# Key-value sums of a global attention: fp32 products with a ones column in place of fp16 parts, the feature squares shared with GpSimd

### What does this kernel compute?

```python
def _layernorm(t, w, b):
    mean = t.mean(-1, keepdims=True)
    std = jnp.std(t, axis=-1, ddof=1, keepdims=True)
    return w * ((t - mean) / (std + EPS)) + b
...
qkv = xf @ qkv_w.T + qkv_b
qkv = qkv.reshape(B, N, HEADS, 3 * HEADC).transpose(0, 2, 1, 3)
q, k, v = jnp.split(qkv, 3, axis=-1)
k = _layernorm(k, kln_w, kln_b)
v = _layernorm(v, vln_w, vln_b)
kv = jnp.einsum('bhnd,bhne->bhde', k, v) / N
av = jnp.einsum('bhnd,bhde->bhne', q, kv)
...
x = x + _L2_conv_ref(_ln_c(x), ...)
```

### What was edited?

Keys and values stay in fp32. Each tile of the arena is 260 columns wide instead of 256, and column 256 is set to one, so that a product of 129 columns gives the sum of k v and of k. The sum of v is taken by a product with 32 columns of ones, four tiles side by side in the partitions of one bank; one more product adds the four. The tiles are taken in five groups (8, 8, 8, 4, 4), in the order 0, 1, 3, 4, 2. GpSimd squares groups 0 and 1 and adds up the groups of four for 0, 1 and 2 in two steps; ScalarE squares 2, 3 and 4, and VectorE reduces 3 and 4. The lower bound of the variance is a bias of the first logarithm. The preparation of the later kernel moves from the start of this stage to the stage of the first convolution, where GpSimd no longer zeroes the padding partitions (the convolution's products run over 96 partitions), and its scratch moves in memory. A wait of the next stage's copies on the fp16 parts goes away with them.

```diff
         def conv1_gpsimd(pool):
             pool.wait_ge(sem("x_ready"), 2 * NCH)
-            pool.wait_ge(sem("c_zero"), 1)
-            for t in shifted1 + [kb1]:
-                nc.gpsimd.memset(t[3 * C:4 * C, :], 0.0).then_inc(sem("c_pad"), 1)
-            pool.wait_ge(sem("c_pad"), B + 1)
+            conv3_prepare(pool)
             for j in range(NCH):
...
+        KVW = 2 * P + 4
+        kvs = arena[:, 0:NT * KVW].rearrange("p (t c) -> p t c", t=NT)
         ksq = [dft_sb[:, 5120 + 2048 * i:5120 + 2048 * (i + 1)] for i in range(2)]
-        kvh, kvl = (A[2 + i].bitcast(F16).rearrange("p (t c) -> p t c", t=NT) for i in range(2))
+        k_add = arena[:, NT * KVW:NT * KVW + 1024]
         std = dft_sb[:, 0:2 * S // L2D]
         m_w, m_b = dft_sb[:, 2048:2112], dft_sb[:, 2112:2176]
         kvw, kvb = dft_sb[:, 2176:2432], dft_sb[:, 2432:2688]
-        t1, t2, kvm, rT, tT = (dft_sb[:, 2700 + 128 * i:2700 + 128 * (i + 1)] for i in range(5))
+        t1, t2, kvm, rT, tT, v_sum = (dft_sb[:, 2700 + 128 * i:2700 + 128 * (i + 1)] for i in range(6))
         skc, cv, hb = cols(1), cols(1), cols(1)
         h1 = [dft_sb[:, 4096 + i * CH:4096 + (i + 1) * CH] for i in range(2)]
         dtmp = [dft_sb[:, 5120 + i * CH:5120 + (i + 1) * CH] for i in range(2)]
-        NP2 = NT // 2
-        GRP = 4
-        NG2 = NP2 // GRP
+        GROUPS = ((0, 2), (2, 2), (4, 2), (6, 1), (7, 1))
+        ORDER = (0, 1, 3, 4, 2)
+
+        def group(g):
+
+            return slice(4 * GROUPS[g][0], 4 * (GROUPS[g][0] + GROUPS[g][1]))
+
+        def std_of(g):
+
+            return std[:, 64 * group(g).start:64 * group(g).stop]
 
         def gal_tensor(pe):
...
-            pe.wait_ge(sem("d_ev"), NP2)
-            pe.wait_ge(sem("ones16"), 1)
-            for t in range(NT):
-                g = t // (2 * GRP)
-                if t % (2 * GRP) == 0:
-                    pe.wait_ge(sem("d_lo"), g + 1) if g < NG2 - 1 else pe.wait_ge(sem("d_lo3"), 1)
-                first, last = t == 0, t == NT - 1
-                k, v, kl, vl = kvh[:, t, 0:P], kvh[:, t, P:2 * P], kvl[:, t, 0:P], kvl[:, t, P:2 * P]
-                nc.tensor.matmul(bank[4][:, 0:P], k, v, start=first, stop=False)
-                nc.tensor.matmul(bank[4][:, 0:P], k, vl, start=False, stop=False)
-                nc.tensor.matmul(bank[6][:, 0:1], k, ones16[:, 0:1], start=first, stop=False)
-                nc.tensor.matmul(bank[4][:, 0:P], kl, v, start=False, stop=last)
-                nc.tensor.matmul(bank[6][:, 0:1], kl, ones16[:, 0:1], start=False, stop=last)
-                nc.tensor.matmul(bank[5][:, 0:P], ones16, v, start=first, stop=False)
-                mm = nc.tensor.matmul(bank[5][:, 0:P], ones16, vl, start=False, stop=last)
+            pe.wait_ge(sem("d_one"), 1)
+            for i, g in enumerate(ORDER):
+                pe.wait_ge(sem("d_kh"), i + 1)
+                for t in range(group(g).start, group(g).stop):
+                    nc.tensor.matmul(bank[4][:, 0:P + 1], kvs[:, t, 0:P], kvs[:, t, P:2 * P + 1], start=(t == 0), stop=(t == group(2).stop - 1))
+                for t in range(group(g).start, group(g).stop):
+                    q = slice(t % 4 * C, (t % 4 + 1) * C)
+                    mm = nc.tensor.matmul(bank[5][q, 0:P], ones[:, 0:C], kvs[:, t, P:2 * P], start=(t < 4), stop=(group(2).stop - 4 <= t < group(2).stop))
             mm.then_inc(sem("d_sum"), 1)
+            pe.wait_ge(sem("d_vs"), 1)
+            nc.tensor.matmul(bank[6][:, 0:P], ones[:, :], v_sum, start=True, stop=True).then_inc(sem("d_vb"), 1)
             pe.wait_ge(sem("d_kvm"), 1)
...
         def gal_scalar(act):
-            size = 2 * P * 2 * GRP
-            n = size // L2D
-
             def square(g):
-                act.wait_ge(sem("d_ev"), GRP * (g + 1))
-                if g >= 2:
-                    act.wait_ge(sem("d_red"), g - 1)
-                nc.scalar.activation(ksq[g % 2], arena[:, g * size:(g + 1) * size], ACT.Square).then_inc(sem("d_sq"), 1)
+                act.wait_ge(sem("d_ev"), 2 * (GROUPS[g][0] + GROUPS[g][1]))
+                if g == 2:
+                    act.wait_ge(sem("d_padd"), 2)
+                elif g == 3:
+                    act.wait_ge(sem("d_padd"), 4)
+                n = group(g).stop - group(g).start
+                to = ksq[g % 2][:, 0:n * 2 * P] if g < 4 else ksq[1][:, 4 * 2 * P:8 * 2 * P]
+                nc.scalar.activation(to.rearrange("p (t c) -> p t c", t=n), kvs[:, group(g), 0:2 * P], ACT.Square).then_inc(sem("d_sq"), 1)
 
             def inverse(g):
 
-                s = std[:, g * n:(g + 1) * n]
-                act.wait_ge(sem("d_var"), g + 1)
-                nc.scalar.activation(s, s, ACT.Ln).then_inc(sem("d_std"), 1)
-                act.wait_ge(sem("d_std"), 4 * g + 1)
+                s, done = std_of(g), 4 * ORDER.index(g)
+                act.wait_ge(*((sem("d_padd"), 2 * g + 2) if g < 3 else (sem("d_red"), g - 2)))
+                nc.scalar.activation(s, s, ACT.Ln, bias=e_("tiny"), scale=1.0 / (L2D - 1)).then_inc(sem("d_std"), 1)
+                act.wait_ge(sem("d_std"), done + 1)
                 nc.scalar.activation(s, s, ACT.Exp, scale=0.5).then_inc(sem("d_std"), 1)
-                act.wait_ge(sem("d_std"), 4 * g + 2)
+                act.wait_ge(sem("d_std"), done + 2)
                 nc.scalar.activation(s, s, ACT.Ln, bias=e_("eps5")).then_inc(sem("d_std"), 1)
-                act.wait_ge(sem("d_std"), 4 * g + 3)
+                act.wait_ge(sem("d_std"), done + 3)
                 nc.scalar.activation(s, s, ACT.Exp, scale=-1.0).then_inc(sem("d_std"), 1)
 
-            def high(g):
-                act.wait_ge(sem("d_kh"), g + 1)
-                nc.scalar.activation(kvh[:, g * 2 * GRP:(g + 1) * 2 * GRP, :], kvs[:, g * 2 * GRP:(g + 1) * 2 * GRP, :], ACT.Copy).then_inc(sem("d_hi"), 1)
-
-            ln_scalar(act, 4, LN_EPS[4], lambda j: square(j // 2 - 2) if j in (4, 6) else None)
-            inverse(0)
-            square(2)
-            inverse(1)
+            def also(j):
+                if j == 6:
+                    inverse(0)
+                if j == 8:
+                    square(2)
+
+            ln_scalar(act, 4, LN_EPS[4], also)
             square(3)
-            high(0)
-            inverse(2)
-            high(1)
-            inverse(3)
-            high(2)
-            high(3)
+            square(4)
+            for g in ORDER[1:]:
+                inverse(g)
...
-            size = 2 * P * 2 * GRP
-            n = size // L2D
-
             def take(j):
                 for p in (2 * j, 2 * j + 1):
                     dve.wait_ge(sem("d_kv"), p + 1)
-                    v_.tensor_tensor(kvs[:, 2 * p:2 * p + 2, :], bank[6 + p % 2].rearrange("p (t c) -> p t c", t=2),
+                    v_.tensor_tensor(kvs[:, 2 * p:2 * p + 2, 0:2 * P], bank[6 + p % 2].rearrange("p (t c) -> p t c", t=2),
                                      kvb.unsqueeze(1).to_broadcast([128, 2, 2 * P]), ALU.add).then_inc(sem("d_ev"), 1)
 
             def variance(g):
-                s = std[:, g * n:(g + 1) * n]
-                dve.wait_ge(sem("d_sq"), g + 1)
-                v_.tensor_reduce(s, ksq[g % 2].rearrange("p (g d) -> p g d", d=L2D), AX_X, ALU.add).then_inc(sem("d_red"), 1)
-                dve.wait_ge(sem("d_red"), g + 1)
-                v_.tensor_scalar(s, s, 1.0 / (L2D - 1), 1e-19, ALU.mult, ALU.max).then_inc(sem("d_var"), 1)
+                dve.wait_ge(sem("d_sq"), g - 1)
+                part = ksq[1][:, (g - 3) * 4 * 2 * P:(g - 2) * 4 * 2 * P]
+                v_.tensor_reduce(std_of(g), part.rearrange("p (g d) -> p g d", d=L2D), AX_X, ALU.add).then_inc(sem("d_red"), 1)
 
             def normalise(g):
-                dve.wait_ge(sem("d_std"), 4 * (g + 1))
-                part = arena[:, g * size:(g + 1) * size].rearrange("p (g d) -> p g d", d=L2D)
-                v_.tensor_tensor(part, part, std[:, g * n:(g + 1) * n].unsqueeze(2).to_broadcast([128, n, L2D]), ALU.mult).then_inc(sem("d_kh"), 1)
+                dve.wait_ge(sem("d_std"), 4 * ORDER.index(g) + 4)
+                n = group(g).stop - group(g).start
+                part = kvs[:, group(g), 0:2 * P].rearrange("p t (g d) -> p t g d", d=L2D)
+                v_.tensor_tensor(part, part, std_of(g).rearrange("p (t g) -> p t g", t=n).unsqueeze(3).to_broadcast([128, n, 2 * P // L2D, L2D]),
+                                 ALU.mult).then_inc(sem("d_kh"), 1)
 
             def also(j):
                 if j >= 1:
                     take(j - 1)
-                if j == 5:
-                    variance(0)
+                if j == 7:
+                    normalise(0)
 
             ln_vector(dve, 4, lambda j: ch(xn, j), also=also)
             take(NCH - 1)
-            variance(1)
-            normalise(0)
-            variance(2)
-            normalise(1)
             variance(3)
-            normalise(2)
-            normalise(3)
-            g = NG2 - 1
-            dve.wait_ge(sem("d_hi"), NG2)
```

(61 more changed lines are left out.)

### What did one profiled run look like?

One profiled execution on the slowest core, in us unless ns is written; L12 is line 12 of the kernel. 1 busy time (PEld: TensorE's weight loads), 2 busy tenths in 40 slices (PEclk: granted clock), 3 DMA queues, 4 the chain that ended last, 5 costly groups with the idle time before them and its releaser, 6 DMA issues.

```text
span 670.3 us, 13105 instructions
## 1 busy us (share of the span) xinstructions
PE 552.3 (82%) x5468; PEld 304.3 (45%) x5468; DVE 379.3 (57%) x631; ACT 355.3 (53%) x493; POOL 310.5 (46%) x224
## 2 busy tenths in 40 slices
PE   5878999999769688899689545993689989999965
PEld 3335666666533553523546345452213334555353
DVE  4567898888727733106844894338987530000773
ACT  3638888888738728138726771472324540001871
POOL 3028888888924218144128552520566640111420
PEclk9879999999979679799769958896689999999976
DMA  9400000000000004830000000059800088300003
GB/s 362 176 1 3 1 2 2 1 2 2 2 0 1 1 17 105 205 75 0 1 17 1 0 1 1 0 101 210 191 1 1 7 212 222 91 2 2 1 1 125
DMA packets 11434, 36.02 MB, mean 54 GB/s; under 512 B 1777, under 2 KB 1777, under 8 KB 10993
## 3 DMA queue, kind: packets, MB, share of 16 engines
q1 hardware_dynamic: 11376, 35.20, 20.0%
HBM read 9.53 MB, written 2.10 MB: 17 GB/s over the span
## 4 chain that ended last, share of the span: by engine, by line
PE 54%; DVE 19%; ACT 9%; POOL 7%; issue 5%; SPq 4%; DMA 2%; DVEq 0%; ACTq 0%; POOLq 0%
PE psum L1458 10%; PE psum L187 6%; PE psum L195 5%; PE psum L292 4%; SPq L823 3%; POOL arena L551 3%; POOL arena L558 3%; PE psum L328 3%; PE psum L319 2%; ACT rs L218 2%; PE psum L1217 2%; PE psum L1201 2%; PE psum L945 2%; PE psum L670 2%; DVE arena L1063 2%
## 5 line engine op out<-in xcount | busy, mean ns | idle before, releaser
L234 DVE TENSOR_TENSOR xn<-psum,rs 128x512 f32<-128x512 f32 x56 | 38.7, 691 | 154.9 <-ACT rs L220 154.6
L551 POOL TENSOR_TENSOR arena<-arena,small 128x1024 f32<-128x1024 f32 x32 | 60.8, 1901 | 43.0 <-DVE small L506 42.9
L1458 PE MATMUL psum<-arena,w_sb 128*32 128x512 f16 (+3 forms) x1232 | 72.1, 376 | 3.0 <-DMA arena<-dft_sb 3.0
L558 POOL TENSOR_TENSOR arena<-arena 128x1024 f16<-128x1024 f32 x32 | 68.5, 2142 | 9.0 <-ACT arena L435 8.2
L187 PE MATMUL psum<-x_sb,ep 128*128 128x512 f32 x128 | 67.4, 620 | 0.0
L195 PE MATMUL psum<-sq,ep 128*128 128x512 f32 x128 | 66.2, 601 | 1.0 <-ACT sq L212 1.0
L212 ACT ACTIVATE sq<-psum 128x512 f32<-128x512 f32 x64 | 37.6, 587 | 46.4 <-PE psum L187 46.4
L1458 PEld LDWEIGHTS psum<-arena,w_sb 128*32 128x32 f16 x1232 | 36.7, 96 | 38.1 <-DMA arena<-dft_sb 2.3
L218 ACT ACTIVATE rs<-psum,ep 128x512 f32<-128x512 f32 x64 | 43.6, 682 | 8.6 <-PE psum L195 8.5
L501 DVE TENSOR_TENSOR arena<-psum,bias_nm 128x1024 f32<-128x1024 f32 x32 | 39.2, 1224 | 15.2 <-PE psum L319 14.3
L707 POOL TENSOR_TENSOR arena<-xn,arena 128x512 f16<-128x512 f32 x24 | 27.8, 1158 | 40.2 <-DVE arena L733 40.2
(11 more groups left out here) (256 smaller groups left out, 1331.1 us busy)
## 6 DMA issues: line engine op xcount, KB each, us to landing
arena<-xn SPq DMA_DIRECT2D x16, 512.0 KB, 8.9
arena<-dft_sb SPq DMA_DIRECT2D x14, 268.0 KB, 5.0
lp<-in_late SPq DMA_DIRECT2D x1, 2706.5 KB, 17.1
arena<-xn SPq DMA_DIRECT2D x18, 130.0 KB, 2.4
x_sb<-in_x SPq DMA_DIRECT2D x4, 512.0 KB, 5.7
arena<-in_rel SPq DMA_DIRECT2D x1, 2048.0 KB, 11.2
out<-x_sb SPq DMA_DIRECT2D x4, 512.0 KB, 2.6
arena<-dft_sb SPq DMA_DIRECT2D x7, 269.8 KB, 4.9
```

The costliest lines, as they stand in the source:

```text
L234: nc.vector.tensor_tensor(dst(j), src(bank[j % 4]), src(ch(rs, j % 4)), ALU.mult).then_inc(sem("ln_xn"), 1)
L551: nc.gpsimd.tensor_tensor(s, s, a_mx[:, 16 * (u % 4):16 * (u % 4) + 16].unsqueeze(2).to_broadcast([128, 16, N]), ALU.subtract).then_inc(se ...
L558: nc.gpsimd.tensor_tensor(plo[v % 2], pt[v % 2], phi[v % 2], ALU.subtract).then_inc(sem("a_pl"), 1)
L1458: mm = nc.tensor.matmul(bank[4 + j % 4][b * C:(b + 1) * C, first * W:last * W], w[:, (dy * 2 + a) * C:(dy * 2 + a + 1) * C], img[:, y + fi ...
```

### What were the times without the change?

| what | value |
|---|---|
| median of 3 runs | 674.97 us (672.63 to 675.2) |
| time of the profiled execution | 673.01 us |
| its span | 670.3 us |
| TensorE busy | 552.3 us, 82% |
| VectorE busy | 379.3 us, 57% |
| ScalarE busy | 355.3 us, 53% |
| GpSimd busy | 310.5 us, 46% |
| mean granted clock of TensorE | 0.895 |

### What happened to the run time?

Run time went down by 2.6%.

| what | before | changed |
|---|---|---|
| median, first comparison | 675.09 us (672.63 to 675.22) | 657.42 us (654.78 to 658.7) |
| span of the profiled execution | 670.3 us | 656.8 us |
| TensorE busy | 552.3 us | 551.5 us |
| VectorE busy | 379.3 us | 362.9 us |
| ScalarE busy | 355.3 us | 345.9 us |

The ratio is 0.974, with a 95% interval from 0.9707 to 0.9774. In a second comparison it was 0.9787 (0.9758 to 0.9815), 658.69 us against 672.97 us.

The account below looks back on a forecast made before the run. VectorE was taken to set the 33.3 us from last eviction to first small step; the terms sum to 19 us instead of 33, a gain of 14 less about 0.3: 675.0 minus 13.7 is 661.3 us, range 655 to 667.

Parts of the forecast that it names:

- What bounds the stage: Last eviction to first small step on the sums: 33.3 us, all on the chain, set by VectorE's whole-group reductions and normalisations.
- The last eviction, 1.5 us later: Eviction loop: normalising the first group inside it delays the last eviction of keys and values by about 1.5 us.
- Two half reductions and then a square and four roots, 11.3 us: After the last eviction: two half reductions, 2.3 us, then ScalarE's square and four inverse roots, about 9 us.
- The last normalisation, 2.3 us: After the roots: the last normalisation takes 2.3 us and counts in the path to the sums.
- The last products, 4 us: End of the path on TensorE: last eight 129-column products, 0.25 us each or 0.5 at halved clock, plus backlog: 4 us.
- GpSimd's sums fit beside the layer norm: During the layer norm: GpSimd squares and sums two groups, 5 us a square, 4 us the two adds, fitting beside the loop.
- The moved preparation hides: Kernel preparation on GpSimd, about 26 us long, moves to the convolution, where it should hide.
- The extra product of the value sum, 0.3 us: Value sum: its extra product costs about 0.3 us, taken off the 14 us gain.
- The slower ending that was named: Preparation slows the convolution's evictions, strided GpSimd adds of twice their estimate stall the roots: 679 us; chance of slower 0.02.

### Why was the prediction right, and where it was off?

The prediction said 661 us (655 to 667), by a gain of 13.7 us; the kernel measured 657.4 us in one comparison and 658.7 us in another. The main cause is the removal of the fp16 splitting. With the fp32 sums alone, and groups, reductions and GpSimd's preparation as before, the stretch from the stage's first weight mean to the first step on the sums took 51.4 us instead of 63.1; the whole change brought it to 48.2. That is 11.7 of 14.9 us. With the splitting put back into the changed kernel it took 62.0 us. Of the 11.7 us, 5.4 are VectorE no longer held up by GpSimd's subtractions, and 6.1 are the high part (1.92 us on ScalarE) and the low part (4.11 us on GpSimd) that stood between a normalisation and TensorE's products.

The time came out inside the range, and the mechanism, the removed splitting, was the right one. The path was not right in each step: the prediction added up VectorE and ScalarE to the last normalisation, and in the trace the chain leaves them one group earlier and stays on TensorE. That the sum is near is in part luck, as the two paths end 1.8 us apart.

Point by point:

- **What bounds the stage.** It was said that VectorE sets the 33 us from the last eviction to the sums, and that GpSimd's subtractions slow it. The first held for 20.1 us only (380.01 to 400.12 us); then came ScalarE's high part, GpSimd's low part and 7 us of TensorE. The second held: in the kernel with fp32 sums alone VectorE's part took 14.7 us instead of 20.1, each normalisation 2.28 or 2.29 us. Three subtractions added to the changed kernel, for which nobody waits, made the stage 8.4 us longer and stretched four normalisations from 6.95 to 17.73 us.
- **The last eviction, 1.5 us later.** It came 1.4 us later: it ended 31.4 us after the stage's beginning instead of 30.0, with the normalisation of 2.28 us in front of it.
- **Two half reductions and then a square and four roots, 11.3 us.** From the last eviction to the end of the last root it was 10.1 us (383.07 to 393.21). The square and the roots, put at 9, took all of it; the 2.3 us of reductions cost nothing, as they ran beside them: ScalarE took the roots of the second group at 384.06 us, while VectorE reduced until 385.41 us.
- **The last normalisation, 2.3 us.** It took 2.29 us, but nothing waited for it: it ended at 395.53 us, and TensorE, at work without a gap since 389.22 us, came to its products at 397.34 us.
- **The last products, 4 us.** It was 4.4 us from the end of the last normalisation to the first small step: 1.8 us of backlog and 2.6 us for the last eight tiles. The rate was read rightly. The eight 129-column products of the second group took 3.81 us, 0.48 us each at a granted clock of 0.50 (1.2 GHz), after TensorE had been idle for 4.6 us. The last eight took 1.98 us, 0.25 us each at 1.00 (2.4 GHz), after TensorE had worked on without a gap. With the value sums, the second group took 4.82 us where the first, at full clock, had taken 2.60. The 2.2 us between them are more than the whole backlog, so by these rows (an estimate) the half clock is what put TensorE on the chain ahead of the last normalisation. No run tests it.
- **GpSimd's sums fit beside the layer norm.** A square took 3.60 us where 5 were estimated, the two adds 2.9 where 4 were. One add took 3.81 us instead of 1.89 beside a normalisation, off the path.
- **The moved preparation hides.** It is 27.5 us long (350.33 to 377.86 us before), where 26 were said. The stage of the first convolution took 48.9 us in both traces (250.35 to 299.29 us before, 252.01 to 300.91 us after). Put back to its old place with all else changed, the preparation made ScalarE wait 15.1 us for the first sums and the kernel took 674.8 us, the time of before. So this move, which the prediction treated as free, is a condition of GpSimd's sums, though not of the fp32 sums.
- **The extra product of the value sum, 0.3 us.** The small steps took 4.7 us instead of 4.6.

The terms add up to 14.9 us of gain where 13.7 was forecast. The rest of the miss isn't in the stage. Outside it the eight traces of both kernels and their variants differ by up to 7 us, and the two comparisons gave 17.7 and 14.3 us. Within one kernel the shorter executions have the higher granted clock (of the changed kernel in the second comparison, 656.77 us at 0.909, three near 658.7 us at 0.899 to 0.902); between kernels the traces don't follow it, and what sets this spread stays open.

The slower ending that was named, with strided adds of twice their estimate that stall the roots, did not come: the adds took less than estimated. That late sums on GpSimd do stall the roots, and by them the whole stage, is shown by the changed kernel with the preparation put back, where ScalarE waited 15.1 us.

How GpSimd and VectorE hold each other up is seen best in the kernel before (start us, busy us, line, operation):

```profile
389.73 2.28 DVE L1056 TENSOR_REDUCE dft_sb<-dft_sb 128x512 f32<-128x2048 f32 x1
392.04 1.99 DVE L1058 TENSOR_SCALAR dft_sb<-dft_sb 128x512 f32<-128x512 f32 x1
```

GpSimd's first two subtractions ran from 389.17 to 397.96 us, about 4.4 us each. The range step (TENSOR_SCALAR) behind the reduction took 1.99 us where it took 0.43 without them. Of the two normalisations that took 8.36 us, 3.8 us more than twice 2.28, the first took 6.16 us and ended 2.2 us after the second subtraction. In the changed kernel it went the other way round: GpSimd's add of 1.89 us began 0.22 us after the start of a normalisation of 2.28 us and took 3.81 us.

The Trainium skill, SBUF — State Buffer, section "Who interferes with whom", says that VectorE shares one pair of ports with GpSimd, which is an exclusive lock, and that a VectorE instruction with two inputs in SBUF contends with a GpSimd one that reads SBUF. Its section "Summary: rules for kernel authors" says that the one of the two that issues second is blocked until the first has finished. The normalisation and the add above agree. The section "Who interferes with whom" of the same page says that a VectorE tensor_reduce never contends, and the trace agrees: the 2.28 us reduction at 389.73 us kept its time while GpSimd was subtracting.

### What carries over to other kernels?

Count what splitting fp32 into fp16 parts saves TensorE before paying for it. Here it saved nothing: seven fp16 products for each tile took 6.96 us for sixteen tiles, two fp32 products 6.86 us at the same mean clock. And it asked for two passes over the data, on ScalarE and on GpSimd or VectorE: weigh those passes in the stage's chain. Work on GpSimd isn't free because nobody waits for it: set beside VectorE's normalisations, which have two operands in SBUF, it added 3.6 us for each subtraction. So place it beside instructions that read PSUM (evictions kept 0.68 us here), beside reductions (2.28 us kept), or in a stage where VectorE is idle. One operand is no safe sign: a range step with one input went from 0.43 to 1.99 us. And when a stage's other engines get faster, look at who ends the chain then: here it was TensorE, which came back from an idle stretch at half clock. When one engine's early result feeds another engine's fixed order, first clear the road in front of it, as the moved preparation did.

### What did the runs show of the hardware that was not expected?

- Five one-operand copies of 128x2048 on GpSimd, for which nobody waited, stretched the changed kernel's four normalisations from 6.95 us to 13.35 us, so it doesn't take two operands on GpSimd's side.
- Three subtractions of 128x2048 in their place stretched them to 17.73 us: 3.6 us for each, which is most of the 4.11 us that such a subtraction took in the kernel before.
- Two fp32 products (129 and 128 columns) for each tile took TensorE as long as seven fp16 products (five of 128 columns, two of one): 6.86 and 6.96 us for sixteen tiles, both at a mean granted clock of 0.75.
- A GpSimd square of 128x2048, which reads one source twice, took 3.60 us, less than the subtraction of two different sources of the same size (4.11 us in the kernel before, fp32 less fp16 to fp16).
- VectorE's evictions from PSUM kept 0.68 us each (0.678 to 0.692 us) while GpSimd squared beside them.
